# A convolution, attention and mixture-of-experts kernel: low parts on VectorE, 128-row selection products, an earlier standard deviation

### Which function is being tuned?

```python
# 1. deformable bottleneck: 1x1 conv -> group norm -> relu; om = 3x3 conv (offsets x, offsets y, mask);
#    bilinear sampling of 9 taps at the offsets, times sigmoid(mask); 1x1 over taps; norm, relu; 1x1; norm; relu(out + x)
# 2. attention on 256 tokens of each batch, one head of 256
t = t + attn(layernorm(t))
# 3. mixture of experts: 8 experts, the best 2 for each token
xf = layernorm(t)
probs = softmax(xf @ gate_w + expert_bias)
rw, sel = top_k(probs, 2);  rw = rw / (rw.sum(-1) + 1e-8)
for e in range(8):
    hidden = silu(xf @ w_gate[e]) * (xf @ w_value[e])       # 256 -> 512
    out += combine[:, e] * (hidden @ w_out[e])              # 512 -> 256
t = t + out
```

### What was edited?

The low parts of the down weights and of the last quarter of the gate weights, which GpSimd made, are made by VectorE: the gate's in one instruction over 1,024 columns with the rest, the down weights' at the end of each step of its loop. The products that select offsets and masks multiply all 128 rows by a matrix with zeros in the half that is not wanted, instead of 64 rows; the matrix has twice the planes (18 rather than 9, of 128 x 128) and is loaded by a DMA of its own. The inverse standard deviation of batch 3 is computed ahead of all scatters, and VectorE's instruction that uses it stands before the router's next top-k. The diff has its context cut:

```diff
...
-    sel_om = np.zeros((P, 3, 3, P), np.float32)
+    sel_om = np.zeros((P, 2, 3, 3, P), np.float32)
...
-                            sel_om[row, a, g, c0:c0 + 16] = 1
+                            sel_om[row, j, a, g, c0:c0 + 16] = 1
...
-            pool.dma_start(sel_sb[:], sel.rearrange("p (a m) -> p a m", m=P)).then_inc(S["ld_sel"], 16)
+            sel_v = sel.rearrange("p (a m) -> p a m", m=P)
+            pool.dma_start(sel_om_sb, sel_v[:, 0:NSEL_OM, :]).then_inc(S["ld_sel"], 16)
+            pool.dma_start(sel_sb[:], sel_v[:, NSEL_OM:, :]).then_inc(S["ld_sel"], 16)
...
-            for b in range(B - 1):
+            for b in range(B):
                 inv_std("ln2", Q_LN2 + b * TB, TB, b + 1)
-            for i in range(2):
-                scatter(i)
-            inv_std("ln2", Q_LN2 + 3 * TB, TB, 4)
-            for i in range(2, TT):
+            for i in range(TT):
                 scatter(i)
...
-            def down_low(j):
-
-                e = pool.value_load(tile_e[0:1, bass.ds(j, 1)], min_val=0, max_val=NE - 1)
-                pool.wait_ge(S["wo_hi"], j + 1)
-                pool.tensor_tensor(wo_r[:, 1, :], wo_all[:, bass.ds(e * (FT * C), FT * C)], wo_r[:, 0, :].bitcast(F32),
-                                   ALU.subtract).then_inc(S["wo_lo"], 1)
-
-            def gate_low_end(j):
-
-                e = pool.value_load(tile_e[0:1, bass.ds(j, 1)], min_val=0, max_val=NE - 1)
-                pool.wait_ge(S["wg_hi"], j + 1)
-                pool.tensor_tensor(wg_r[:, 1, WG_DVE:CT * FE], wg_all[:, bass.ds(e * (CT * FE) + WG_DVE, CT * FE - WG_DVE)],
-                                   wg_r[:, 0, WG_DVE:CT * FE].bitcast(F32), ALU.subtract).then_inc(S["wg_lo_end"], 1)
...
             def step(s, odd, slot_, landed):
-                gate_low_end(s + 1)
                 if not isinstance(s, int) or s >= 2:
                     add(s - 2, odd)
                 row_numbers(s - 1, 1 - odd, slot_, landed)
-                down_low(s)
-
-            pool.wait_ge(S["table"], 1)
-            gate_low_end(0)
-            gate_low_end(1)
-            down_low(0)
...
-                r = slice(64 * j, 64 * j + 64)
...
-                    pe.wait_ge(S["ld_sel"], 16)
+                    pe.wait_ge(S["ld_sel"], 32)
...
-                    last = pe.matmul(pb[sel_bank(n)][:, h * HW:(h + 1) * HW], sel_sb[r, a * 3 + g, :], om_r[r, h, :],
+                    last = pe.matmul(pb[sel_bank(n)][:, h * HW:(h + 1) * HW], sel_om_sb[:, 9 * j + a * 3 + g, :], om_r[:, h, :],
                                      start=True, stop=True)
...
             slots(0)
+            shift(3, 2)
             router_top(1)
-            shift(3, 2)
...
                 e = expert_of(s + 1)
-                weights_low(s + 1, wg_all, wg_r, WG_DVE, e, "wg_hi", "wg_lo")
+                weights_low(s + 1, wg_all, wg_r, CT * FE, e, "wg_hi", "wg_lo")
                 weighted(s - 1, 1 - odd, slot_, landed)
                 weights_low(s + 1, wv_all, wv_r, CT * FE, e, "wv_hi", "wv_lo")
+                weights_low(s, wo_all, wo_r, FT * C, expert_of(s), "wo_hi", "wo_lo")
...
             rows_in(1, 1)
             weights_low(1, wv_all, wv_r, CT * FE, e, "wv_hi", "wv_lo")
+            weights_low(0, wo_all, wo_r, FT * C, expert_of(0), "wo_hi", "wo_lo")
```

More of the change, by code:

```diff
@@ L148, in conv_attn_moe_kernel @@
         woff_sb = sb("woff_sb", [P, 6, 64])
-        SEL_HX, SEL_HY = 9, 9 + G3
+        NSEL_OM = 2 * 9
+        SEL_HX, SEL_HY = 0, G3
         NSEL = SEL_HY + 2 * G3
@@ L187, in conv_attn_moe_kernel @@
         msk = sb("msk", [P, 2, 512])
+        early_at = (nc.sbuf_base + 31) // 32 * 32
         early = Area("early", 3 * B * CT * HW)
@@ L191, in conv_attn_moe_kernel @@
         om = early.part(2, HW)
+        sel_om_sb = nc.alloc_sbuf_tensor_at("sel_om_sb", [P, NSEL_OM * P], F32R, offset=early_at + 4 * early.at).rearrange(
+            "p (a m) -> p a m", m=P)
         x_sb = sb("x_sb", [P, CT, T])
@@ L239, in conv_attn_moe_kernel @@
         pad_rows = sb("pad_rows", [P, ROW])
-        WG_DVE = 3 * CT * FE // 4
         early.at = 0
@@ L259, in conv_attn_moe_kernel @@
         t2_set ln2_var ln2_rs ln2_ab xn2 xt2 xt2_ev lg_mm lg_set lg_sub lg_exp picked_set rank_mm pos_set row_set slot_set cnt_mm table pad_row_set pads_set
-        t2_st pad_st scat_done gx0 gx1 gx2 gx3 xg_mm xg_hi xg_lo wg_hi wg_lo wv_hi wv_lo wg_lo_end g_mm u_mm silu h_set ht_mm ht_hi ht_lo wo_hi wo_lo yo_mm yo_ev ids_turn ids_set add_turn added
+        t2_st pad_st scat_done gx0 gx1 gx2 gx3 xg_mm xg_hi xg_lo wg_hi wg_lo wv_hi wv_lo g_mm u_mm silu h_set ht_mm ht_hi ht_lo wo_hi wo_lo yo_mm yo_ev ids_turn ids_set add_turn added
         dve_chain zeros_set pool_z woff_z""".split()
@@ L902, in up @@
                 pe.wait_ge(S[w_lo], j + 1)
-                if w is wg_r:
-                    pe.wait_ge(S["wg_lo_end"], j + 1)
                 for k in range(CT):
@@ L1667, in step @@
                 e = expert_of(s + 1)
-                weights_low(s + 1, wg_all, wg_r, WG_DVE, e, "wg_hi", "wg_lo")
+                weights_low(s + 1, wg_all, wg_r, CT * FE, e, "wg_hi", "wg_lo")
                 weighted(s - 1, 1 - odd, slot_, landed)
                 weights_low(s + 1, wv_all, wv_r, CT * FE, e, "wv_hi", "wv_lo")
+                weights_low(s, wo_all, wo_r, FT * C, expert_of(s), "wo_hi", "wo_lo")
             dve.wait_ge(S["table"], 1)
             e = expert_of(0)
-            weights_low(0, wg_all, wg_r, WG_DVE, e, "wg_hi", "wg_lo")
+            weights_low(0, wg_all, wg_r, CT * FE, e, "wg_hi", "wg_lo")
             weights_low(0, wv_all, wv_r, CT * FE, e, "wv_hi", "wv_lo")
@@ L1677, in _ @@
             e = expert_of(1)
-            weights_low(1, wg_all, wg_r, WG_DVE, e, "wg_hi", "wg_lo")
+            weights_low(1, wg_all, wg_r, CT * FE, e, "wg_hi", "wg_lo")
             hidden(0, 0)
```

### Where does the old version spend its time?

How to read it: one execution, slowest core, us unless ns; L and a number is a source line. 1 busy time by engine, 2 the same in 40 slices (tenths; PEclk the granted TensorE clock), 3 DMA queues, 4 the chain that set the end, 5 groups by cost and what they waited for, 6 DMA issues and landing times.

```text
span 312.6 us, 5441 instructions
## 1 busy us (share of the span) xinstructions
PE 255.1 (82%) x1410; PEld 198.7 (64%) x1410; DVE 220.2 (70%) x503; ACT 175.3 (56%) x284; POOL 170.8 (55%) x147
## 2 busy tenths in 40 slices
PE   7877899999876899834283899999999999999940
PEld 5656455554666899723262687777787777878730
DVE  0487866778757777863740488898988889888840
ACT  0176677642335565502220788778787887878810
POOL 3202633240202001027740489999999999999982
PEclk9997899999985999975556899999999999999965
DMA  7799900000650002053892003324233242422322
GB/s 217 218 364 387 363 4 2 0 0 2 212 192 0 2 0 69 34 172 134 247 187 71 0 18 41 64 34 65 37 47 56 34 68 34 56 47 38 47 20 31
DMA packets 23937, 28.25 MB, mean 90 GB/s; under 512 B 4080, under 2 KB 18928, under 8 KB 23792
## 3 DMA queue, kind: packets, MB, share of 16 engines
q1 hardware_dynamic: 16880, 20.26, 20.4%
q0 software_dynamic: 4224, 6.37, 12.2%
q10 hardware_dynamic: 2816, 1.43, 2.0%
HBM read 20.46 MB, written 7.59 MB: 90 GB/s over the span
## 4 chain that ended last, share of the span: by engine, by line
PE 31%; DMA 28%; POOL 12%; DVE 10%; issue 8%; ACT 6%; POOLq 4%; ACTq 0%; SPq 0%; DVEq 0%
DMA out<-early,ids 24%; PE bank L607 5%; PE bank L709 4%; POOL parts L458 4%; POOL routed L420 3%; PE bank L593 3%; POOL parts L465 3%; DMA routed<-xrow,slot 2%; POOLq L456 2%; PE bank L514 2%; PE bank L550 2%; PE bank L569 2%; PE bank L529 2%; PE bank L803 2%; PE bank L581 1%
## 5 line engine op out<-in xcount | busy, mean ns | idle before, releaser
L458 POOL TENSOR_TENSOR parts<-wo_all,parts 128x1024 fp32r<-128x1024 f32 x23 | 57.6, 2506 | 1.9 <-ACT parts L1169 1.9
L451 POOL DMA_INDIRECT out<-early,ids x23 | 47.4, 2062 | 6.9 <-issue 4.1
L1634 DVE TENSOR_TENSOR parts<-wg_all,parts 128x768 fp32r<-128x768 f32 x24 | 38.4, 1601 | 11.9 <-ACT parts L1169 8.2
L404 POOL TENSOR_TENSOR rstd<-var_e,neg_half 128x2 f32<-128x2 f32 (+2 forms) x13 | 9.8, 759 | 60.1 <-DVE var_e L1400 38.1
L411 POOL TENSOR_TENSOR parts<-wv_all,parts 64x512 fp32r<-64x512 f32 x12 | 16.2, 1347 | 32.4 <-DVE parts L1289 22.4
L897 PE MATMUL bank<-parts 128*128 128x512 f32 x92 | 32.0, 430 | 0.9 <-ACT parts L1175 0.9
L1169 ACT ACTIVATE parts<-wo_all 128x1024 fp32r x23 | 24.4, 1060 | 14.4 <-PE bank L930 14.4
L906 PE MATMUL bank<-parts 128*128 128x512 f32 x92 | 30.8, 416 | 0.0
L1169 ACT ACTIVATE parts<-wg_all 128x1024 fp32r x24 | 25.5, 1062 | 8.7 <-issue 8.4
L901 PE MATMUL bank<-parts 128*128 128x512 f32 x92 | 29.4, 402 | 0.4 <-DVE parts L1639 0.4
L1634 DVE TENSOR_TENSOR parts<-wv_all,parts 128x1024 fp32r<-128x1024 f32 x24 | 29.5, 1230 | 0.0
(11 more groups left out here) (188 smaller groups left out, 574.9 us busy)
## 6 DMA issues: line engine op xcount, KB each, us to landing
wg_all<-in_w_gate SPq DMA_DIRECT2D x8, 512.0 KB, 9.3
wv_all<-in_w_value SPq DMA_DIRECT2D x8, 512.0 KB, 12.2
wo_all<-in_w_out SPq DMA_DIRECT2D x8, 512.0 KB, 6.9
early<-routed SPq DMA_DIRECT2D x24, 132.5 KB, 2.6
parts<-in_sel POOLq DMA_DIRECT2D x1, 1152.0 KB, 6.2
x_sb<-in_x SPq DMA_DIRECT2D x4, 256.0 KB, 4.5
out<-t_tok SPq DMA_DIRECT2D x4, 256.0 KB, 2.1
routed<-pad_rows SPq DMA_DIRECT2D x5, 132.5 KB, 4.7
```

Of the source, the lines that this page charges most:

```text
L451: pool.indirect_dma_start(out, bass.IndirectOffsetOnAxis(ap=ids[:, slot_:slot_ + 1], axis=0), y_moe[:, slot_, :], None, compute_op=ALU.add ...
L458: pool.tensor_tensor(wo_r[:, 1, :], wo_all[:, bass.ds(e * (FT * C), FT * C)], wo_r[:, 0, :].bitcast(F32), ALU.subtract).then_inc(S["wo_lo" ...
L1634: dve.tensor_tensor(w[:, 1, 0:n], w_all[:, bass.ds(e * (CT * FE), n)], w[:, 0, 0:n].bitcast(F32), ALU.subtract).then_inc(S[done], 1)
```

### How fast was the old version?

| | |
|---|---|
| time, median of 3 runs | 312.99 us (310.92 to 316.36) |
| the profiled execution: its time, its span | 314.38 us, 312.6 us |
| TensorE matmuls busy | 255.1 us (82%) |
| VectorE busy | 220.2 us (70%) |
| ScalarE busy | 175.3 us (56%) |
| GpSimd busy | 170.8 us (55%) |
| chain that ended last | TensorE 31%, DMA 28%, GpSimd 12%, VectorE 10% |

### What happened to the run time?

Run time went down by 3.3%.

The kernel after takes 301.82 us (median of 4 runs, 300.40 to 302.48), the kernel before 314.68 us in its 4 runs beside them; the ratio is 0.967 (0.959 to 0.975). It is faster, by 2.5 to 4.2%.

What follows compares the result with a forecast made beforehand. The prediction took GpSimd to bound the loop before and VectorE after. From 313.0 us, +2.6 (loop), -0.9 (scatters' chain), -3 (backlog) and -0.8 (tail) gave 311.1; it predicted 311 us, range 305.5 to 317.5.

Steps and rivals of the forecast that it cites:

- GpSimd bounded the loop, and VectorE bounds it after: Expert loop of 23 tiles: GpSimd bounds its 5.53 us step; without both subtractions there, VectorE bounds it, never idle.
- The step would grow to 5.65 us: Expert loop: VectorE's work with the down part fills 5.65 us, 0.12 us more a step, +2.6 us over 22 steps.
- The gate's 1.70 us would fall to 1.2 with GpSimd quiet: VectorE's gate subtraction in the loop: 1,024 columns should cost 1.21 us, 0.49 less than the 768 columns' 1.70.
- The tail would lose 0.8 us: After the loop: the down part takes 1.21 rather than 2.4 us, -0.8 us.
- -0.9 us of chain: Ahead of the loop: batch 3's power (0.75 us) leaves the scatters' chain, -0.9 us with its gap.
- -3 us of backlog: Last scatter, 7.42 us to land: batch 3's router comes about 6 us earlier, the queue should be emptier, -3 us.
- The wider products would cost nothing: Selection products over 128 rows: same columns, so no cost; their extra load comes in time.

### Why was the prediction wrong?

Forecast were 311 us (305.5 to 317.5) and no difference over 2%; measured were 301.8 us, 3.3% faster than before (2.5 to 4.2%). The main cause of the outcome is that both subtractions left GpSimd, which issues the adds in order. This alone, with the scatters and the selection products as before, gave 3.0% (2.4 to 3.7%), by a shorter loop step (5.53 to 5.33 us) and a shorter tail. The reordered standard deviation alone gave 1.8% (1.1 to 2.4%), the 128-row products alone 1.4% (0.8 to 1.9%).

**GpSimd bounded the loop, and VectorE bounds it after: right.** With one of the subtractions put back on GpSimd the step was 5.11 us (gate quarter) or 5.26 (down part), both shorter than the 5.33 of the kernel after, and only with both is it 5.53. That VectorE bounds the step of 5.33 was shown by taking half of the value's subtraction (0.54 us) from it: the step fell to 5.04 in the one run of that kernel.

**The step would grow to 5.65 us: wrong, and this is the step of the prediction that failed.** It fell from 5.53 us to 5.33, so that the 19 steps which both traces give in full took 3.9 us less, where the prediction had 22 steps cost 2.6 us more. The sum counted VectorE's work rightly (a gate part of 1.22 us was forecast as 1.21), but carried over a gap that belonged to the old schedule. Between the start of the hidden product and that of the gate part there were 0.86 us in the kernel before:

```profile
255.85 0.62 PE L906 MATMUL bank<-parts 128*128 128x512 f32 x2
...
256.58 0.69 DVE L1647 TENSOR_TENSOR early<-bank,early 128x512 f32<-128x512 f32 x1
...
257.44 1.69 DVE L1634 TENSOR_TENSOR parts<-wg_all,parts 128x768 fp32r<-128x768 f32 x1 [0.17 <-issue]
257.52 0.79 POOL L465 TENSOR_TENSOR parts<-wg_all,parts 128x256 fp32r<-128x256 f32 x1
```

The value product ends at 256.47 and VectorE's hidden product starts 0.11 us later; behind it the expert's number has to be loaded to a register for the gate part's address. In the kernel after:

```profile
246.41 0.62 PE L884 MATMUL bank<-parts 128*128 128x512 f32 x2
...
247.71 0.69 DVE L1625 TENSOR_TENSOR early<-bank,early 128x512 f32<-128x512 f32 x1
...
248.31 1.22 DVE L1612 TENSOR_TENSOR parts<-wg_all,parts 128x1024 fp32r<-128x1024 f32 x1
```

The product had ended at 247.03 and the hidden product started 0.68 us later; from its start to the gate part it is 0.60 us, with no idle time between the two. All eight traces sort so. By the medians over the loop, the distance is 0.84 to 0.85 us where the hidden product started 0.13 to 0.15 us after the product it waits for: the kernel before, those with the scatters' order or the selection products alone, that without half of the value's subtraction, and that with the down part back. It is 0.60 us where the hidden product started 0.63 us or more after it: the kernel after, that with the low parts alone, and that with the gate quarter back. The reading is that VectorE's queue runs ahead of its arithmetic, and that a full engine has passed its waits early and covers the load. That the queue does this was inferred from these traces; the load was not moved by itself. The gap explains 0.26 of the 0.32 us; the other 0.06 are small differences of durations and of how far records overlap.

**The gate's 1.70 us would fall to 1.2 with GpSimd quiet: right.** That it came from GpSimd's subtraction is borne out by the loop and by the first tile of the kernel before. In the loop the gate part at 257.44 (above) takes 1.69 us, 0.75 more than the 0.94 that 768 columns took when hardly met, and GpSimd's quarter of 0.79 us runs within it. The first tile:

```profile
160.91 0.96 DVE L1634 TENSOR_TENSOR parts<-wg_all,parts 128x768 fp32r<-128x768 f32 x1 [3.94 <-ACT parts L1169]
160.97 1.48 POOL L465 TENSOR_TENSOR parts<-wg_all,parts 128x256 fp32r<-128x256 f32 x1 [1.99 <-ACT parts L1169]
161.85 1.69 DVE L1634 TENSOR_TENSOR parts<-wv_all,parts 128x1024 fp32r<-128x1024 f32 x1
```

VectorE has 768 columns first (0.96 us) and GpSimd's quarter takes 1.48 us instead of the 0.74 it takes alone; VectorE's next part then takes 1.69 instead of 1.21. GpSimd's is longer by 0.74 us and VectorE's by 0.48, as if each stood still for a part of the other's. By the Trainium skill, "SBUF — State Buffer", section "SBUF: two separate sides", the two engines share one pair of ports as a lock held for a whole instruction, for a VectorE operation with two operands in SBUF against one of GpSimd that reads SBUF. The trace agrees that the two hold each other up (0.74 us more for the one, 0.48 for the other). The same wait did not come back when the quarter alone was put back on GpSimd: the pieces met for 0.18 us only, and that kernel, at 300.3 us and a ratio of 0.948 (0.942 to 0.954) in its own set of runs, was no slower than the kernel after. So a collision measured in one schedule was no price of the division of work itself.

**The tail would lose 0.8 us: right in direction, the size off fivefold; this is the second term that was mis-sized.** From the last tile's hidden low part to the end it is 13.4 us before and 9.2 after. The prediction counted the shorter subtraction and forgot the adds, which follow each other in GpSimd's order and wait for each other's landing. Before and after, at the end:

```profile
299.24 0.68 DVE L1651 TENSOR_TENSOR parts<-bank,parts 128x512 fp32r<-128x512 f32 x1
299.32 2.43 POOL L458 TENSOR_TENSOR parts<-wo_all,parts 128x1024 fp32r<-128x1024 f32 x1
...
302.38 1.57 POOL L451 DMA_INDIRECT out<-early,ids  x1 [0.63 <-issue]
...
306.92 1.57 POOL L451 DMA_INDIRECT out<-early,ids  x1 [2.77 <-DMA out<-early,ids]
```

```profile
288.02 1.75 POOL L453 DMA_INDIRECT out<-early,ids  x1 [3.38 <-DVE early L1638]
...
289.37 0.69 DVE L1629 TENSOR_TENSOR parts<-bank,parts 128x512 fp32r<-128x512 f32 x1
...
291.58 0.48 DVE L1638 TENSOR_SCALAR early<-bank,early 128x256 f32<-128x256 f32 x1 [1.51 <-PE bank L908]
292.89 1.56 POOL L453 DMA_INDIRECT out<-early,ids  x1 [2.92 <-DVE early L1638]
```

Before, the add of the last but one tile stands behind the down part (299.32, 2.43 us) and goes out at 302.38; the last add must wait for its landing and goes out at 306.92, 3.17 us behind the weighting that it needs. After, the add of the last but one tile goes out at 288.02, before the last tile's hidden low part, and the last one 0.83 us behind its weighting. That is 2.3 of the 4.1 us. The other 1.8 lie ahead of the weighting, which starts 2.21 us behind the hidden low part instead of 4.03 (303.27), since the last products no longer wait for GpSimd's down part; some of this is TensorE's granted clock, 1.00 in these products against 0.50 before (with the low parts alone on VectorE, and a clock of 0.50, it was 3.06 us). Over the loop, too, an add followed its weighting by 4.5 us before and by 0.9 after. With the down part alone back on GpSimd that was 4.0 us and the tail 13.3, with the gate quarter alone back 4.1 and 12.6: it takes both to be gone.

**The scatters: -0.9 us of chain and -3 us of backlog: the total near, 3.9 forecast and 4.6 seen in the two traces, by two errors that in part cancel.** With the standard deviation's order changed alone the last scatter landed 3.24 us after its issue instead of 7.42, which is 4.2 us less and not 3, while the chain up to it gained 0.37 us and not 0.9.

**The wider products would cost nothing: true, but the term put at nothing was a gain.** The prediction took equal columns for equal time; with these products alone the sampling stage ended 1.9 us earlier. A pair of 64-row products among 128-row ones took 0.2 to 0.4 us more than a pair of 128-row ones, by its place, at the same granted clock of 1.00 (0.8 us for three pairs). By the Trainium skill, "TensorE: Matmul & The Clock Gate", section "Why this matters for your kernels", a single product over 32 rows takes the time of one over 128; here, in a stream of both, the durations of the 64-row ones were longer (median 0.33 against 0.28 us from 40 to 60 us), and the measurement decides.

What stays open: the three parts alone add to 6.2% and the whole gave 3.3% (2.5 to 4.2%), against another set of runs of the kernel before. In the set of the three parts the whole change but for the gate's quarter gave 5.2% (4.6 to 5.8%), so that much of the difference seems to lie between the sets. In the traces they add up better: spans shorter by 6.1, 4.4 and 1.5 us, 12.0 in sum, against 14.0, of which 1.6 lie ahead of the change.

### What carries over to other kernels?

When work moves to an engine that then becomes full, count its instructions' distances without its waits: a gap that follows a wait (a register load behind a semaphore) went away with the wait here, 0.26 us of 5.6. When work leaves an engine that also issues serial transfers, look at the order behind it up to the end of the program: the tail was worth as much here (4.1 us) as 19 steps of the loop (3.9). And a duration that is long by a collision belongs to the schedule; give work back to the relieved engine and look again, since a quarter of one subtraction on GpSimd gave the shortest step of the kernels that compute all (5.11 us), with a tail 3.3 us longer than that of the kernel after.

### What did the runs show of the hardware?

- A subtraction with both operands in SBUF on VectorE and one on GpSimd held each other up: 0.74 us became 1.48, 1.21 became 1.69, and 768 columns took 1.69 instead of 0.94 around a GpSimd part of 0.79. With one operand of VectorE's in PSUM they did run at once (0.67 us beside 0.74).
- GpSimd's copy of one column took 0.78 us, or 1.80 beside two VectorE subtractions in a row. Issuing an indirect add took 1.69 us on the quiet GpSimd and 2.11 before.
- Products over 64 rows among products over 128 rows cost TensorE 0.2 to 0.4 us a pair more from start to start, at a granted clock of 1.00.
